# An expert loop moved from split fp32r products to plain fp32 products, with the first weight copied to a fixed buffer

## The chip, the cores and the metric

One core of one Trainium2 chip runs the whole program in one launch. The metric is the device time of an execution in microseconds (us); several executions were timed, and one more was taken by the hardware profiler.

## What is computed

The reference is one layer on a batch of 8 x 256 rows of 128: cross attention on 1601 keys of 64, then a feed-forward block with a shared part (128 to 512 to 128) and a routed part with 8 experts of the same size, of which each row uses two. The part that the change touches is this:

```python
probs = jax.nn.sigmoid(flat @ router_w.T)
scores, idx = jax.lax.top_k(probs, TOPK)
w = scores / (jnp.sum(scores, axis=-1, keepdims=True) + 1e-06)
...
h = jnp.maximum(jnp.einsum('td,edh->teh', flat, ew1) + eb1[None, :, :], 0.0)
eo = jnp.einsum('teh,eho->teo', h, ew2) + eb2[None, :, :]
routed = jnp.einsum('teo,te->to', eo, comb)
return shared + routed.reshape(b, s, -1)
```

## The kernel before

Every engine has its own instruction stream, written out by hand; semaphores join them. Four stages follow one another.

**Attention** takes the 8 batches in turn (the loop of `tensor` at L830). For each half batch PE makes scores (L744), DVE takes row maxima (L1038, L1041), ACT the exponentials (L576, L578), PE turns the probabilities (L762), ACT and DVE copy them out (L586, L1049), and PE multiplies them with the values (L779). Beside it DVE and POOL prepare the routing, and POOL writes each row twice into `xs_d` in DRAM, sorted by expert, with indirect DMAs (L468). In the first four batches ACT also rounds two experts' weights a batch to fp32r (`weights_hi`, L571) and the shared first weight (L636), and POOL subtracts, to have the low half (`split_weights`, L419, and L511). SP brings the weights in the same four batches (L330, L331), after the keys.

**Shared part**: 16 steps of `up` (three fp32r products of 128x512, L878 to L880), `relu_shared` on ACT (L652) and `down` three steps behind (four plain fp32 products of 128x128, L891). PE's instructions of `down(13)` to `down(15)` come after the loop (L926). Meanwhile DVE works out which expert each tile belongs to (L1204 to L1224; semaphores `starts` and `tables`), and SP fills gaps and then loads the first tiles (L374, L384).

**Expert loop**: 39 tiles of up to 128 sorted rows, each for one expert. The expert number is only known at run time, so each engine reads it from a packed table once for six tiles (`experts`, L299) and holds it in registers; addresses into `W`, `b1B` and `b2B` are computed from it. A tile goes through these steps, spread over four rounds of `cycle`:

- PE turns the tile's 128 rows (L935); ACT scales them and rounds to fp32r (L669), DVE makes the low half (L1232).
- PE multiplies with the first weight in three fp32r products of 128x512 (high by high, low by high, high by low: L944 to L946), the rows held stationary.
- DVE adds the bias (L1247). The result has rows on the partitions, so PE turns it in four pieces (L954); ACT applies the relu and rounds (L677), DVE makes the low half (L1251).
- PE multiplies with the second weight: per quarter one product over both halves of the weight (L962) and one with the low half of the activations (L964), eight in all.
- ACT scales the high-by-low part (L683) and the second bias (L679), POOL adds the two (L544), DVE scales the rest and adds (L1243), POOL writes the tile out with an indirect DMA (L538).

SP refills a ring of ten tile buffers (L384). **The end** reads the two expert rows of each input row back, adds them on DVE and stores.

## Time and profile before

| what | us |
|---|---|
| median of three executions | 268.85 |
| lowest, highest | 267.53, 268.95 |
| the profiled execution, its own time | 270.13 |
| its span in the trace | 268.2 |
| PE busy in the span | 231.5 |
| DVE, POOL, ACT busy | 190.0, 156.0, 150.5 |

The span is what the trace covers, from the first to the last recorded work; the rest of the execution's own time, 1.9 us, lies around it. PE is TensorE's matmul row and PEld its weight loads, which overlap. A matmul's recorded duration includes its way through the array, so for a stream of them the distance from start to start is what counts. The granted clock is 1.00 at 2.4 GHz.

### The profile page before, as it was taken

Reading aid. Unit: us, or ns where it says so; the run is one execution under the profiler, and the core shown is the slowest. Engines: PE = TensorE matmul, PEld = TensorE weight load, DVE = VectorE, ACT = ScalarE, POOL = GpSimd, SP = SyncE. Lnnn points to the kernel's source line nnn. Section 1 sums busy time; section 2 is a strip of 40 time slices with the busy share of each in tenths; the row PEclk is TensorE's granted clock in tenths of the full one; section 3 lists DMA queues with packets and bytes.
Section 4 is the critical chain, followed back from the end, with each engine's and each line's share of the span. In section 5 each row is a group of like instructions: output and inputs, shape, how many; then the busy total and the mean of one; then the engine's idle time right before and its main releaser. Section 6 shows DMA issues by size and latency. Waiting matters only on the chain.

```text
span 268.2 us, 5532 instructions
## 1 busy us (share of the span) xinstructions
PE 231.5 (86%) x1561; PEld 178.0 (66%) x1561; DVE 190.0 (71%) x573; ACT 150.5 (56%) x344; POOL 156.0 (58%) x258
## 2 busy tenths in 40 slices
PE   1778699999999999886999998999999999999400
PEld 1545365665757575654678886899899989988300
DVE  1699557588989797856466614888898889888225
ACT  1228777969575756570243332776666767776200
POOL 3721988597986858284475500466666666666600
PEclk9999899999999999997799999999999999999855
DMA  6996008080323112110471312122222222211067
GB/s 200 335 282 216 4 1 262 22 275 8 117 50 116 49 52 56 48 42 18 144 306 42 102 45 60 40 62 61 62 62 63 76 58 67 60 43 33 29 218 262
DMA packets 23838, 27.13 MB, mean 101 GB/s; under 512 B 4033, under 2 KB 18194, under 8 KB 23682
## 3 DMA queue, kind: packets, MB, share of 16 engines
q1 hardware_dynamic: 20724, 20.91, 25.6%
q0 software_dynamic: 2272, 4.72, 5.1%
q10 hardware_dynamic: 814, 1.15, 1.2%
q8 instruction: 14, 0.23, 0.4%
q14 instruction: 14, 0.11, 0.2%
HBM read 19.92 MB, written 6.85 MB: 100 GB/s over the span
## 4 chain that ended last, share of the span: by engine, by line
PE 71%; DVE 9%; POOL 5%; ACT 5%; DMA 4%; issue 3%; ACTq 0%; SPq 0%; DVEq 0%; POOLq 0%
PE ps L779 9%; PE ps L744 9%; PE ps L962 8%; PE ps L954 6%; PE ps L891 6%; PE ps L762 6%; PE ps L944 3%; PE ps L964 3%; PE ps L946 3%; PE ps L945 3%; PE ps L712 2%; DMA eo<-expert_out_scratch 2%; DVE mx L1038 2%; POOL expert_out_scratch L538 2%; PE ps L935 2%
## 5 line engine op out<-in xcount | busy, mean ns | idle before, releaser
L538 POOL DMA_INDIRECT expert_out_scratch<-ysw,xg x39 | 38.3, 983 | 27.1 <-DVE ysw L1243 27.1
L468 POOL DMA_INDIRECT sorted_scratch<-yr,sloti x32 | 31.6, 986 | 22.6 <-DVE sloti L1125 14.9
L962 PE MATMUL ps<-W,hh 128*128 x156 | 41.4, 342 | 0.7 <-DVE hl L1251 0.7
L677 ACT ACTIVATE hh<-ps 128x512 fp32r<-128x512 f32 x39 | 23.4, 599 | 23.8 <-PE ps L954 23.7
L964 PE MATMUL ps<-W,hl 128*128 x156 | 34.7, 223 | 0.0
L744 PE MATMUL ps<-cT,q 64*128 64x512 f32 (+2 forms) x128 | 29.4, 569 | 3.3 <-ACT probs L576 3.1
L762 PE MATMUL ps<-ident,probs 128*128 128x128 f32 x208 | 30.4, 279 | 1.7 <-ACT pT L586 1.7
L962 PEld LDWEIGHTS ps<-W,hh 128*128 128x128 f32 x156 | 29.5, 189 | 1.3 <-issue 1.3
L964 PEld LDWEIGHTS ps<-W,hl 128*128 128x128 f32 x156 | 29.9, 192 | 0.0
L779 PE MATMUL ps<-pT,cpv 128*64 128x256 f32 (+1 forms) x208 | 29.8, 413 | 0.0
L586 ACT COPY pT<-ps 128x512 f32<-128x512 f32 (+2 forms) x48 | 23.4, 548 | 10.5 <-PE ps L762 10.3
L544 POOL TENSOR_TENSOR ylb<-ylo,b2w 128x128 f32<-128x128 f32 x39 | 18.1, 463 | 19.1 <-ACT ylo L683 17.8
L1038 DVE TENSOR_REDUCE mx<-ps 128x1 f32<-128x1024 f32 x16 | 19.5, 1222 | 11.9 <-PE ps L744 11.9
L762 PEld LDWEIGHTS ps<-ident,probs 128*128 128x128 f32 x208 | 22.6, 142 | 7.8 <-issue 7.5
L1251 DVE SCALAR_TENSOR_TENSOR hl<-ps,hh 128x512 fp32r<-128x512 f32 x39 | 26.7, 685 | 0.6 <-ACT hh L677 0.5
L1247 DVE TENSOR_TENSOR rl<-ps,b1B 128x512 f32<-128x512 f32 x39 | 26.5, 680 | 0.6 <-PE ps L946 0.6
L954 PE MATMUL ps<-ident,rl 128*128 128x128 f32 x156 | 23.5, 273 | 0.2
L954 PEld LDWEIGHTS ps<-ident,rl 128*128 128x128 f32 x156 | 19.3, 140 | 5.7 <-DVE rl L1247 0.7
L419 POOL TENSOR_TENSOR W<-Wraw,W 128x256 fp32r<-128x256 f32 x32 | 22.3, 739 | 0.9 <-ACT W L571 0.9
L744 PEld LDWEIGHTS ps<-cT,q 64*128 64x128 f32 x128 | 12.0, 200 | 16.2 <-issue 10.6
L779 PEld LDWEIGHTS ps<-pT,cpv 128*64 128x64 f32 (+1 forms) x208 | 15.6, 147 | 10.7 <-issue 3.4
L576 ACT ACTIVATE probs<-ps,nbias 128x1024 f32<-128x1024 f32 x16 | 18.0, 1126 | 6.6 <-DVE nbias L1042 6.6
(191 smaller groups left out, 523.1 us busy)
## 6 DMA issues: line engine op xcount, KB each, us to landing
Wraw<-in_L_ffn_ew_dram SPq DMA_DIRECT2D x16, 256.0 KB, 5.6
craw<-in_ctx_dram SPq DMA_DIRECT2D x8, 384.0 KB
cpv<-in_ctx_dram SPq DMA_DIRECT2D x8, 384.0 KB
xg<-sorted_scratch SPq DMA_DIRECT2D x39, 66.0 KB, 1.9
b1B<-in_L_ffn_eb_dram SPq DMA_DIRECT2D x1, 2048.0 KB, 7.1
eo<-expert_out_scratch SPq DMA_DIRECT2D x4, 256.0 KB, 4.7
eo<-expert_out_scratch ACTq DMA_DIRECT2D x4, 256.0 KB, 5.1
out_dram<-xa SPq DMA_DIRECT2D x4, 256.0 KB, 2.3
```

The source lines that it names most:

```text
L468: gp.indirect_dma_start(xs_d, bass.IndirectOffsetOnAxis(sloti[b % 2][:, s, k:k + 1], 0), yr[b % YB][:, s, k, :], None).then_inc(sorted_in[ ...
L538: gp.indirect_dma_start(eo_d, bass.IndirectOffsetOnAxis(xg[t % XG][:, DST:DST + 1].bitcast(U32), 0), ysw[t % YW][:], None).then_inc(scatte ...
L586: a.copy(pT[b % 2][:, SLOT0[n]:SLOT0[n + 1], s * P:(s + 1) * P], PT[n % 2][:, 0:len(TURNS[n]) * P].rearrange("p (a b) -> p a b", b=P)).the ...
L744: mm(ps[:, 2 * c + h, d0:d0 + w], q[b % 2][r, s * P:(s + 1) * P], cT[b % 2][r, c0:c0 + w], start=True, stop=True).then_inc(s_done, 1)
L762: last = tr(PT[n % 2][:, a * P:(a + 1) * P], probs[s][:, h, c0:c0 + P], ident[:])
L779: last = mm(PV[n % 2], cpv[b % 2][0:r, j, :], pT[b % 2][0:r, n, :], start=(n < 2), stop=(n >= NKT - 2))
L954: last = tr(ps[:, 3 + t % 2, j * P:(j + 1) * P], rl[t % 2][:, j * P:(j + 1) * P], ident[:])
L962: mm(ps[:, 5 + t % 2, 0:2 * D].rearrange("p (a d) -> p a d", a=2), hh[t % 2][:, k], W[:, :, e[-2], w], start=(j == 0), stop=False)
L964: last = mm(ps[:, 5 + t % 2, 0:D], hl[t % 2][:, k], W[:, 0, e[-2], w], start=False, stop=(j == HB - 1))
L1038: ch.step(v.tensor_reduce(m[:, 0:1], SA, XY, ALU.max, negate=True))
L1247: v.tensor_tensor(rl[i % 2][:], ps[:, 1 + i % 2, :], b1B[:, e[0], :], ALU.add).then_inc(tup_out, 1)
L1251: v.scalar_tensor_tensor(out=hl[t % 2][:], in0=ps[:, 3 + t % 2, :], scalar=0.0, in1=hh[t % 2][:].bitcast(F32), op0=ALU.max, op1=ALU.subtra ...
```

## The change

The expert weights stay in plain fp32 in one buffer `W`, loaded by DMA; their roundings on ACT and subtractions on POOL go. The shared first weight is rounded on POOL instead of ACT. Four small turns on PE at the first batch put the first bias on the partitions (`bT`), and the 2 MB load of `b1B` goes.

In the expert loop DVE copies the tile's first weight (128x512) from `W` to one of three fixed buffers `w1`. PE holds a quarter of it stationary and moves the turned rows past it, in plain fp32: the hidden activations come out with the hidden dimension on the partitions, as the second product wants them. ACT adds the bias and applies the relu on two quarters, DVE on the other two. The second product is four plain fp32 products. DVE adds the scaled second bias itself, so POOL only issues the indirect DMA. The first two rounds of the loop are interleaved with the last three `down` steps of the shared part.

```diff
-        W = sb("W", [P, 2, E, 2 * H], F32R)
+        W = sb("W", [P, E, 2 * H])
+        bT = sb("bT", [P, HB, E])
+        tx = [sb(f"tx{i}", [P, P]) for i in range(2)]
+        w1 = [sb(f"w1{i}", [P, H]) for i in range(3)]
+        hT = [sb(f"hT{i}", [P, HB, P]) for i in range(2)]
...
# sync
+            nc.sync.dma_start(b1_s[:], eb1).then_inc(rest_in, 16)
-            nc.sync.dma_start(b1B[:], eb1.partition_broadcast(P)).then_inc(bias_in, 16)
...
# gpsimd
-                if b < 4:
-                    split_weights(2 * b)
-                    split_weights(2 * b + 1)
+                if b == 0:
+                    pool.wait_ge(sw_in, 32)
+                    gp.tensor_copy(Ws[:, 0, :], Wsraw[:, 1, :]).then_inc(w_hi, 1)
+                    pool.wait_ge(w_hi, 1)
+                    gp.tensor_tensor(Ws[:, 1, :], Wsraw[:, 1, :], Ws[:, 0, :].bitcast(F32), ALU.subtract).then_inc(w_split, 1)
...
+            for t in range(SLT):
+                pool.wait_ge(ty_out, t + 1)
+                gp.indirect_dma_start(eo_d, bass.IndirectOffsetOnAxis(xg[t % XG][:, DST:DST + 1].bitcast(U32), 0),
+                                      ysw[t % YW][:], None).then_inc(scattered[t % YW], 16)
...
# scalar
-                if b == 0:
-                    act.wait_ge(sw_in, 32)
-                    a.copy(Ws[:, 0, :], Wsraw[:, 1, :]).then_inc(w_hi, 1)
-                if b < 4:
-                    weights_hi(2 * b)
-                    weights_hi(2 * b + 1)
...
             def cycle(i, e):
+                if there(i):
+                    act.wait_ge(tx_full, i + 1)
+                    wait(act, tup_full, 2 * (i - 1))
+                    a.activation(tx[i % 2][:], ps[:, 7 * (i % 2), 0:P], ACT.Copy, scale=cols[:, NW:NW + 1]).then_inc(tx_out, 1)
                 if there(i - 1):
                     t = i - 1
+                    act.wait_ge(tup_full, 2 * t + 1)
+                    wait(act, td_full, t - 1)
+                    for j in range(2):
+                        last = a.activation(hT[t % 2][:, j, :], ps[:, 1 + 2 * (t % 2), j * P:(j + 1) * P], ACT.Relu,
+                                            bias=bT[:, j, bass.ds(e[-1], 1)])
+                    last.then_inc(thA_out, 1)
+                    wait(act, ty_out, t - 2)
+                    a.activation(b2w[t % 3][:], b2B[:, e[-1], :], ACT.Copy, scale=xg[t % XG][:, WT:WT + 1]).then_inc(b2w_out, 1)
...
# tensor
+                    for j in range(HB):
+                        tr(ps[:, 6, (j + 1) * E:(j + 2) * E], b1_s[:, j * P:(j + 1) * P], ident[0:E, 0:E])
...
             def cycle(i, e):
                 if there(i):
+                    pe.wait_ge(xg_in[i % XG], 16 * (i // XG + 1))
+                    wait(pe, tx_out, i - 1)
+                    tr(ps[:, 7 * (i % 2), 0:P], xg[i % XG][:, 0:D], ident[:]).then_inc(tx_full, 1)
                 if there(i - 1):
                     t = i - 1
+                    pe.wait_ge(tx_out, t + 1)
+                    pe.wait_ge(w1_out, t + 1)
                     for j in range(HB):
+                        if j == 0:
+                            wait(pe, thA_out, t - 1)
+                        if j == 2:
+                            wait(pe, thB_out, t - 1)
+                            if t == 1:
+                                pe.wait_ge(shared_out, NC - 1)
+                        last = mm(ps[:, 1 + 2 * (t % 2) + j // 2, (j % 2) * P:(j % 2 + 1) * P],
+                                  w1[t % 3][:, j * P:(j + 1) * P], tx[t % 2][:], start=True, stop=True)
+                        if j % 2 == 1:
+                            last.then_inc(tup_full, 1)
                 if there(i - 2):
                     t = i - 2
                     wait(pe, ty_out, t - 1)
+                    if t == 0:
+                        pe.wait_ge(shared_out, NC)
                     for j in range(HB):
+                        if j == 0:
+                            pe.wait_ge(thA_out, t + 1)
+                        if j == 2:
+                            pe.wait_ge(thB_out, t + 1)
+                        last = mm(ps[:, 5 + t % 2, 0:D], hT[t % 2][:, j, :], W[:, e[-2], H + j * P:H + (j + 1) * P],
+                                  start=(j == 0), stop=(j == HB - 1))
                     last.then_inc(td_full, 1)
...
+            e0 = experts(pe, 0)
+            down(SH - 3)
+            cycle(0, window(e0, 0))
+            down(SH - 2)
+            cycle(1, window(e0, 1))
+            down(SH - 1)
+            slot_tiles(pe, cycle, e0, 2)
...
# vector
                     ch.step(v.tensor_copy(rwTh[:], ps[:, 6, 0:E]))
+                    v.tensor_copy(bT[:], ps[:, 6, E:(HB + 1) * E].rearrange("p (j e) -> p j e", e=E))
...
+            def stage(i, e):
+
+                wait(dve, tup_full, 2 * (i - 2))
+                v.tensor_copy(w1[i % 3][:], W[:, e, 0:H]).then_inc(w1_out, 1)
...
             def cycle(i, e):
+                if i >= 2 and there(i):
+                    stage(i, e[0])
                 if there(i - 3):
                     t = i - 3
+                    dve.wait_ge(td_full, t + 1)
+                    dve.wait_ge(b2w_out, t + 1)
                     if t >= YW:
                         dve.wait_ge(scattered[t % YW], 16 * (t // YW))
                     v.scalar_tensor_tensor(out=ysw[t % YW][:], in0=ps[:, 5 + t % 2, 0:D], scalar=xg[t % XG][:, WT:WT + 1],
+                                           in1=b2w[t % 3][:], op0=ALU.mult, op1=ALU.add).then_inc(ty_out, 1)
                 if there(i - 1):
                     t = i - 1
+                    dve.wait_ge(tup_full, 2 * t + 2)
+                    wait(dve, td_full, t - 1)
+                    for j in range(2, HB):
+                        last = v.tensor_scalar(hT[t % 2][:, j, :], ps[:, 2 + 2 * (t % 2), (j - 2) * P:(j - 1) * P],
+                                               bT[:, j, bass.ds(e[-1], 1)], 0.0, ALU.add, ALU.max)
+                    last.then_inc(thB_out, 1)
...
+            e0 = experts(dve, 0)
+            stage(0, e0[0])
+            stage(1, e0[1])
+            add_shared(1)
+            add_shared(2)
+            cycle(1, window(e0, 1))
+            add_shared(3)
+            slot_tiles(dve, cycle, e0, 2)
```

## Rows read from the trace of the kernel before

**Rows 1.** The page's first part: busy time, share of span, instructions.

```profile
PE 231.5 (86%) x1561; PEld 178.0 (66%) x1561; DVE 190.0 (71%) x573; ACT 150.5 (56%) x344; POOL 156.0 (58%) x258
```

**Rows 2.** Busy by stretch: window, length; PE, PEld, DVE, ACT, POOL; clock, DMA, GB/s.

```profile
169.50:240.00 70.50, 70.41 (x521) 63.93 (x520) 61.17 (x130) 49.33 (x130) 46.49 (x65) 1.00 0.21 59
```

**Rows 3.** Timeline of PE in the expert loop: start, length, engine, line, operation.

```profile
173.70 0.29 PE L935 MATMUL ps<-ident,xg 128*128 128x128 f32 x1
173.75 0.48 PE L944 MATMUL ps<-W,txh 128*128 x1
...
174.53 0.60 PE L954 MATMUL ps<-ident,rl 128*128 128x128 f32 x4
174.89 0.37 PE L962 MATMUL ps<-W,hh 128*128 x1
...
175.85 0.29 PE L935 MATMUL ps<-ident,xg 128*128 128x128 f32 x1
...
214.97 0.29 PE L935 MATMUL ps<-ident,xg 128*128 128x128 f32 x1
215.31 0.49 PE L944 MATMUL ps<-W,txh 128*128 x1
```

**Rows 4.** Timeline of weight loads, last four down steps of the shared part.

```profile
159.11 3.65 PEld L891 LDWEIGHTS ps<-w2s,sh 128*128 128x128 f32 x32 [0.24 <-issue]
162.68 0.25 PEld L935 LDWEIGHTS ps<-ident,xg 128*128 128x128 f32 x2
```

**Rows 5.** ACT's groups by line and form: busy us, mean ns; idle before, releaser.

```profile
L669 ACT ACTIVATE txh<-ps,cols 128x128 fp32r<-128x128 f32 x39 | 14.1, 362 | 6.7 <-PE ps L935 4.7 <-issue 2.0
L679 ACT ACTIVATE b2w<-b2B,xg 128x128 f32 x39 | 15.3, 393 | 0.0
```

**Rows 6.** DVE copies by form, and L1247's register work (min/median/max ns).

```profile
L1149 DVE CAST onesR<-ones 128x128 fp32r<-128x128 f32 x1 | 0.2, 218 | 0.0
L1150 DVE CAST run<-runi 128x8 fp32r<-128x8 f32 x1 | 0.2, 160 | 0.0
L1049 DVE COPY pT<-ps 128x384 f32<-128x384 f32 x8 | 4.4, 555 | 5.2 <-PE ps L762 4.8
...
L1247 DVEq FUSED_REGOPS  x39: 119/155/199, 165.3 to 246.9; - x39
```

**Rows 7.** Timeline of DVE and SP: the expert table, and the first tile loads.

```profile
151.29 0.15 DVE L1224 TENSOR_TENSOR expert_of<-epack 1x7 int32<-1x7 f32 x1
...
158.64 5.03 SPq L384 DMA_DIRECT2D xg<-sorted_scratch  x5
```

**Rows 8.** End of the expert loop, timeline of PE, DVE and POOL.

```profile
250.98 0.22 PE L964 MATMUL ps<-W,hl 128*128 x1
...
253.27 0.35 DVE L1243 SCALAR_TENSOR_TENSOR ysw<-ps,xg,ylb 128x128 f32<-128x128 f32 x1 [1.79 <-POOL ylb L544]
253.90 0.98 POOL L538 DMA_INDIRECT expert_out_scratch<-ysw,xg  x1 [0.66 <-DVE ysw L1243]
```

**Rows 9.** Chain that ended last, first batch: start, length, engine, tile, line.

```profile
26.51 1.89 ACT W L571 x2
28.40 0.50 ACT pT L586
...
29.59 0.57 DVE pT L1049
```

**Rows 10.** DVE timeline, and busy by stretch, just behind it.

```profile
28.57 0.21 DVE L1042 TENSOR_SCALAR nbias<-mx 128x1 f32<-128x1 f32 x1
...
31.00:34.50 3.50, 3.50 (x12) 1.50 (x11) 1.79 (x3) 0.73 (x3) 3.50 (x6) 0.54 0.02 5
```

**Rows 11.** DVE lines beside POOL (min/median/max ns), POOL's DMA beside the second.

```profile
L1029 DVE TENSOR_TENSOR xv<-xn,vB x8: 394/395/1014, 13.8 to 102.5; 128x256 f32<-128x256 f32 x8
...
L1083 DVE TENSOR_SCALAR yr<-xa,mv,rstd x4: 407/409/412, 130.9 to 138.5; 128x256 f32<-128x256 f32 x4
...
138.39 1.00 POOL L468 DMA_INDIRECT sorted_scratch<-yr,sloti  x1 [0.31 <-issue]
```

More of the change, by code:

```diff
@@ L192, in xattn_moe_kernel @@
         rw_s = sb("rw_s", [E, D])
+        b1_s = sb("b1_s", [E, H])
+        bT = sb("bT", [P, HB, E])
         bvB = sb("bvB", [P, D])
@@ L252, in xattn_moe_kernel @@
         cpv_in = [sem("cpv_in0"), sem("cpv_in1")]
-        sw_in, w_in = sem("sw_in"), [sem(f"w_in{e}") for e in range(E)]
+        sw_in, w_in = sem("sw_in"), sem("w_in")
         consts = sem("consts")
@@ L300, in experts, with window, slot_tiles @@
             return {f: eng.snap((v // 8 ** (f + 2)) % 8 if f > -2 else v % 8, min_val=0, max_val=E - 1) for f in range(-2, G)}
-        def slot_tiles(eng, cycle):
+        def window(e, n):
+            return {-2: e[n - 2], -1: e[n - 1], 0: e[n]}
+        def slot_tiles(eng, cycle, e, n0):
             for h in range(SLG):
-                e = experts(eng, h)
                 for n in range(G):
-                    cycle(G * h + n, {-2: e[n - 2], -1: e[n - 1], 0: e[n]})
+                    if G * h + n >= n0:
+                        cycle(G * h + n, window(e, n))
+                if h + 1 < SLG:
+                    e = experts(eng, h + 1)
         def expert_rows(b):
@@ L412, in _ @@
             gp.memset(mhalf[:], -0.5).then_inc(consts, 1)
-            def split_weights(e):
-                pool.wait_ge(w_hi, e + 2)
-                for a in range(4):
-                    w = slice(a * H // 2, (a + 1) * H // 2)
-                    last = gp.tensor_tensor(W[:, 1, e, w], Wraw[:, 1, e, w], W[:, 0, e, w].bitcast(F32), ALU.subtract)
-                last.then_inc(w_split, 1)
             def over_rows(col):
@@ L531, in _ @@
             sort_rows(B - 1)
-            def cycle(i, e):
-                if there(i - 3):
-                    t = i - 3
-                    pool.wait_ge(ty_out, t + 1)
-                    gp.indirect_dma_start(eo_d, bass.IndirectOffsetOnAxis(xg[t % XG][:, DST:DST + 1].bitcast(U32), 0),
-                                          ysw[t % YW][:], None).then_inc(scattered[t % YW], 16)
-                if there(i - 2):
-                    t = i - 2
-                    pool.wait_ge(ty_half, t + 1)
-                    wait(pool, ty_out, t - 1)
-                    gp.tensor_tensor(ylb[t % 2][:], ylo[t % 2][:], b2w[t % 2][:], ALU.add).then_inc(ty_bias, 1)
-            for i in range(SLT + 3):
-                cycle(i, None)
+            for t in range(SLT):
+                pool.wait_ge(ty_out, t + 1)
+                gp.indirect_dma_start(eo_d, bass.IndirectOffsetOnAxis(xg[t % XG][:, DST:DST + 1].bitcast(U32), 0),
+                                      ysw[t % YW][:], None).then_inc(scattered[t % YW], 16)
         @block.scalar
@@ L566, in queries @@
                 a.activation(q[b % 2][:], MJ, ACT.Identity, bias=bqk[:, 0:1]).then_inc(q_out, 1)
-            def weights_hi(e):
-                act.wait_ge(w_in[e], 32)
-                a.copy(W[:, 0, e, :], Wraw[:, 1, e, :]).then_inc(w_hi, 1)
             def exps(g):
@@ L924, in _ @@
                     places(B - 1)
-            for n in range(SH - LAG, SH):
-                down(n)
-            pe.wait_ge(w_split, E + 1)
-            def tile_xT(i):
-                pe.wait_ge(xg_in[i % XG], 16 * (i // XG + 1))
-                wait(pe, txl_out, i - 1)
-                tr(ps[:, 7 * (i % 2), 0:P], xg[i % XG][:, 0:D], ident[:]).then_inc(tx_full, 1)
             def cycle(i, e):
-                if there(i + 1):
-                    tile_xT(i + 1)
                 if there(i):
-                    pe.wait_ge(txl_out, i + 1)
-                    wait(pe, tup_out, i - 1)
-                    y = ps[:, 1 + i % 2, :]
-                    mm(y, txh[i % 2][:], W[:, 0, e[0], 0:H], start=True, stop=False)
-                    mm(y, txl[i % 2][:], W[:, 0, e[0], 0:H], start=False, stop=False)
-                    mm(y, txh[i % 2][:], W[:, 1, e[0], 0:H], start=False, stop=True).then_inc(tup_full, 1)
+                    pe.wait_ge(xg_in[i % XG], 16 * (i // XG + 1))
@@ L955, in cycle @@
-                    last.then_inc(th_full, 1)
+                        if j == 0:
[6 more added lines that the diff above has]
+                                  w1[t % 3][:, j * P:(j + 1) * P], tx[t % 2][:], start=True, stop=True)
```

88 lines of the change are left out of this document (18 added, 70 removed).

## The prediction

> **What bounds the kernel now.** I began with busy times. PE leads with 231.5 of 268.2 us, then DVE with 190.0 [rows 1]. A share over the whole span says little, so I took the busy times by stretch: in the expert loop, from 169.5 to 240 us, PE is busy 70.41 of 70.50 us at a granted clock of 1.00 (2.4 GHz), DVE 61.17, ACT 49.33, POOL 46.49 [rows 2]. The timeline of PE gives the price of a tile: from L935 to the next L935, 173.70 to 175.85, are 2.15 us. Inside it the three wide products take 0.78 us (173.75 to 174.53), the four turns 0.36 (to 174.89), the eight products with the second weight 0.96, and the turn of the rows hardly shows, 0.05 [rows 3]. Where the engines read the next six experts the gap from L935 to L944 is 0.34 instead of 0.05 us, so 0.29 us is lost there, six times in the loop [rows 3].
>
> POOL is close behind: its DMA takes 0.98 us, and its chain (DMA, sum, DVE's scaling, DMA) also closes only once a tile. It shows at the end, where PE's last product starts at 250.98 and POOL's last DMA only at 253.90 [rows 8]. What follows that DMA (its landing, the read back, the sums, the stores) the change leaves alone.
>
> **PE's part of the loop.** A tile has now 16 recorded products. The new tile has one turn and eight plain fp32 products. The shared part shows what such a product costs: its last four down steps are 16 of them, recorded as 32 loads and matmuls, two each, and their weight loads start at 159.11 with the next line's at 162.68. That is 3.57 us for 32, or 0.1116 us a record and 0.223 a product [rows 4]. It is the same form, 128x128 by 128x128, with another stationary operand for each. So the new tile is 17 records, 1.90 us, against 2.15. Part by part: up goes from 0.78 to 0.89 (dearer), down from 0.96 to 0.89, the turn of the rows from 0.05 to 0.11, and the four other turns, 0.36, go. The gain is the turning, not the arithmetic.
>
> The Trainium skill, page "FP8 and Floating Point Precision", section "TensorE Precision Notes", says that true FP32 makes four passes through the array. It speaks against the change; counted on the wide products of [rows 3] (0.78 for three of 512 columns, so four of them would be 1.04), up would cost 1.04 and not 0.89, and the sum would be 39 x 0.15 = 5.9 us worse. The row of a whole plain product, 0.223, is nearer, and I go by it.
>
> **The whole loop.** down(13) would begin at 159.11 + 8 x 0.1116 = 160.0. From there PE has 24 records of down, 39 turns, and twice 39 x 8 records: 687, or 76.7 us, to 236.7. The six reads of experts cost 6 x 0.29 = 1.7; the first read now stands ahead of down(13), 0.2 by my estimate, as PE's queue runs ahead of the array. Last start near 238.5, end 238.75 with a record's length of 0.29 [rows 3]. Nothing waits in the fill: the table is there at 151.4, the first tile is asked for at 158.64, one a microsecond after it [rows 7], and PE wants them at 160.9 and 162.2. ACT reads the table between two relus of the shared part, DVE copies two first weights and adds the shared sums ahead of the need: PE's down(0) comes at 165.0, the last shared sum some 0.9 us after down(15) ends at 163.9. Behind the last product DVE's scaling and POOL's start cost 0.63 (253.27 to 253.90), so POOL's last DMA starts near 239.4 instead of 253.90 [rows 8]: 14.5 us earlier.
>
> **What must hide under 1.90 us a tile.** ACT: one scaling, two relus with bias, the bias row. With 0.362 for three of them and 0.393 for the last it is 1.48 [rows 5]. DVE: the copy, the scaling 0.35, two relus, which I price as the scaling [rows 8]. The copy of 128x512 from SBUF to SBUF is not in the trace. From below, 0.218 is the copy of 128 elements; from above, 555 ns for 384 out of PSUM makes 0.69 for 512. The slope between 8 and 128 elements within SBUF, 58 ns for 120, gives 0.40, and I take it, as the same memory [rows 6]. So DVE has 1.45, at most 1.74. Addresses from registers take 0.155 each on its sequencer [rows 6], three instead of one; two more, not hidden, would make 1.76 to 2.05. POOL has only its DMA, 0.98 [rows 8]. The waits have a whole round to spare: `w1` has three buffers, the second product comes one round after the relus, and in front of `down` there is the next tile's `up`, 0.89. If that cover were gone, each relu (0.36) would stand on PE's path. SP loads a tile per microsecond and ten ahead, so a faster loop does not outrun it.
>
> **Attention.** In the first batch the chain runs through ACT's roundings, 1.89 us for the last two, then the probabilities' copy at 28.40, then DVE's at 29.59 [rows 9]. Without them ACT would copy at once, but DVE is busy with the maxima until 28.78 [rows 10] and is late next: its copy starts at 28.78 instead of 29.59, a gain of 0.8 us, not 1.9. Later roundings and all of POOL's subtractions are off the path. Against it stands one more small DVE copy ahead of the second maxima: 0.2 us from L1150's 0.16 [rows 6]. The four small turns on PE and the extra load fall in PE's wait for the exponentials and before the waits that need them: nothing. Together 0.6 us, between nothing and 1.9.
>
> Right behind it PE runs at a granted clock of 0.54 from 31.0 to 34.5 us, after a stretch with pauses [rows 10]. With shorter pauses the clock may stay up: half of 3.5 us at most, some 1.6. I leave it out of the sum and keep it as a case.
>
> **Sum.** 14.5 + 0.6 = 15.1 us. Against the profiled execution's 270.13 that is 255.0; the median of the runs stands 1.28 lower, so 268.85 - 15.1 = 253.7. A measurement here can tell about 0.5%, 1.3 us.
>
> **Rivals.**
> The clock stays up in the second batch: 1.6 less, 252.1. For it speaks that the pause goes; against, that DVE still holds PE back.
>
> DVE becomes the bound: its upper sum of 1.74 with register work in the open, 2.0 to 2.2. At 2.1 it is 38 x 0.20 = 7.7 us more, 261.4. Against it: one such address was hidden so far, and DVE had only 61 of 70.5 us.
>
> The copy collides with POOL's DMA and the time gets worse. L1029, which reads two tensors from SBUF, took 1014 ns once beside POOL's subtractions, 395 otherwise [rows 11]. If the copy waits out a whole DMA, 0.98, and then takes 0.69, DVE has 0.98 + 0.69 + 3 x 0.35 = 2.72 us, and 38 x 0.82 = 31 us more give 285. It decides from a round of 2.30 on, where 38 x 0.40 eats the gain. Against it: L1083 takes 407 to 412 ns, with POOL's DMA beside it or without (138.39) [rows 11]. The Trainium skill, page "SBUF — State Buffer", section "Who interferes with whom", has DVE's two-port copies and GpSimd lock each other out; the row of L1083 shows no such wait, which is why its chance stays small.
>
> It saves no PE time: if a record cost what one costs now on average (2.15 / 16 = 0.134), 17 would be 2.28, 14.5 us more, 268.2: no change. Against it is [rows 4].
>
> **Chances.** Forecast 0.60; clock 0.20; DVE bound 0.10; no PE time saved 0.05; collision 0.05. Faster 0.90, within 0.5% 0.05, slower 0.05. The range leaves out the last three, 0.20. Below: the clock case, and the reads of experts hidden (1.7), 250.4. Above: attention gains nothing (0.6), and each record costs 0.120, as the eight with the second weight do now (0.96 / 8) [rows 3], 687 x 0.0084 = 5.8 more: 260.1, taken as 260.0.
>
> **What would show it.** Right: start to start of PE's turns 1.90 us with PE without gaps, 8 + 8 + 1 records; POOL's last DMA near 238.8 (239.4 less 0.6); ACT's first pT copy of the second batch at once behind the one before. Wrong: DVE without idle time and a `w1` copy over 0.85 us, PE waiting for `w1` or `hT`; records further apart than 0.120; a granted clock below 1.00 in the loop. A gain under 8 us would say that PE is no longer what sets the pace.

## The result, and the profile after

The changed kernel takes 254.66 us (median of 4 runs, 253.08 to 256.75), beside 268.57 for the kernel before on the same chip: a ratio of 0.946 [0.941, 0.951]. The forecast was 253.7 in a range of 250.4 to 260.0. The profiled execution took 253.94 us by its own time, with a span of 252.2, where the one of before had 270.13 and 268.2. Its own time lies 0.7 below the median of its runs; that of before lay 1.28 above. The sum was made in profiled time and came to 255.0, so by the traces it promised 1.1 us too little. Against the median of the runs it promised 1.0 too much: 253.7, and 254.66 was measured.

The page of the changed kernel, busy times and costliest groups (columns as in [rows 1] and [rows 5]):

```profile
PE 219.2 (87%) x1604; PEld 174.5 (69%) x1604; DVE 164.7 (65%) x574; ACT 133.0 (53%) x335; POOL 115.5 (46%) x188
...
L531 POOL DMA_INDIRECT expert_out_scratch<-ysw,xg x39 | 37.3, 957 | 50.3 <-DVE ysw L1213 50.0
...
L1220 DVE TENSOR_SCALAR hT<-ps,bT 128x128 f32<-128x128 f32 x78 | 23.8, 347 | 25.9 <-PE ps L915 25.4
...
L646 ACT ACTIVATE tx<-ps,cols 128x128 f32<-128x128 f32 x39 | 14.3, 367 | 16.1 <-PE ps L903 16.1
...
L1202 DVE COPY w<-W 128x512 f32 x39 | 18.4, 473 | 3.9 <-issue 3.8
```

PE is still first, and what the others wait for inside the loop is PE: DVE's relus for L915, ACT's scaling for L903. POOL waits 50.0 us for DVE's scaled rows, which are there late because PE's products are.

Busy times by stretch of the changed kernel, the expert loop (columns as in [rows 2]):

```profile
170.00:235.00 65.00, 65.00 (x585) 65.00 (x584) 43.53 (x136) 43.79 (x138) 33.16 (x35) 1.00 0.25 67
```

PE is busy all the time at a granted clock of 1.00, DVE only 67% of it. At 1.90 us a tile the stretch holds 34.3 tiles, so DVE has 1.27 us of work in each and ACT 1.28.

PE's timeline of one tile in that stretch (start, duration, idle time before in brackets if there is any):

```profile
197.55 0.27 PE L903 MATMUL ps<-ident,xg 128*128 128x128 f32 x1
197.65 1.06 PE L915 MATMUL ps<-tx,w 128*128 128x128 f32 x8
198.55 1.06 PE L929 MATMUL ps<-W,hT 128*128 x8
199.44 0.27 PE L903 MATMUL ps<-ident,xg 128*128 128x128 f32 x1
```

From turn to turn are 1.89 us, against 2.15 in [rows 3]: 8 + 8 + 1 records, without a gap. The entry into the loop on the same engine:

```profile
157.17 0.49 PE L862 MATMUL ps<-sb2hl,onesR 2*128 2x512 f32 x1
157.59 2.05 PE L864 MATMUL ps<-w2s,sh 128*128 128x128 f32 x16
160.06 0.33 PE L903 MATMUL ps<-ident,xg 128*128 128x128 f32 x1 [0.41 <-DMA xg<-sorted_scratch]
160.22 1.06 PE L864 MATMUL ps<-w2s,sh 128*128 128x128 f32 x8
...
163.01 0.27 PE L903 MATMUL ps<-ident,xg 128*128 128x128 f32 x1
163.12 1.06 PE L915 MATMUL ps<-tx,w 128*128 128x128 f32 x8
164.33 1.15 PE L929 MATMUL ps<-W,hT 128*128 x8 [0.15 <-issue]
165.32 0.27 PE L903 MATMUL ps<-ident,xg 128*128 128x128 f32 x1
```

and its end, on PE and POOL:

```profile
234.46 2.06 PE L929 MATMUL ps<-W,hT 128*128 x16
...
236.18 0.96 POOL L531 DMA_INDIRECT expert_out_scratch<-ysw,xg  x1 [0.82 <-DVE ysw L1213]
237.44 0.96 POOL L531 DMA_INDIRECT expert_out_scratch<-ysw,xg  x1 [0.30 <-issue]
```

**Where the 16.0 us of span went.** I cut both traces at two places. The mark is the start of the last bias product of the shared part: 157.17 here (L862, above) and 158.69 before, 0.42 ahead of the first shared product in [rows 4]. The other is the start of POOL's last DMA: 237.44 here, 253.90 in [rows 8]. So 1.52 us come from ahead of the mark, the loop went from 95.21 to 80.27, which is 14.94, and the stretch behind POOL's last DMA grew from 14.30 to 14.76, which takes 0.46 back. That last stretch lay between 14.5 and 15.0 in all the kernels below, whatever was edited, so I read nothing into it. The table uses the same cuts for all of them (us, of the profiled execution):

| kernel | mark | loop | median of the runs | ratio to before |
|---|---|---|---|---|
| before | 158.69 | 95.21 | 268.57 | |
| changed | 157.17 | 80.27 | 254.66 | 0.946 [0.941, 0.951] |
| a_four_turns | 156.97 | 95.87 | 269.93 | 1.000 [0.995, 1.004] |
| a_round_back | 157.39 | 80.17 | 255.71 | 0.952 [0.946, 0.957] |
| a_copy_twice | 155.02 | 79.76 | 253.94 | 0.947 [0.940, 0.953] |
| a_copy_after_scale | 157.27 | 80.05 | 254.07 | 0.946 [0.938, 0.955] |
| a_no_bias_turns | 155.95 | 80.01 | 252.45 | 0.943 [0.934, 0.953] |
| a_downs_first | 154.89 | 81.20 | 254.73 | 0.951 [0.941, 0.961] |
| a_again | 157.49 | 80.21 | 254.05 | 0.949 [0.942, 0.955] |
| b_no_pool_sum | 157.75 | 92.81 | 266.42 | 0.988 [0.981, 0.994] |
| b_1turn | 157.41 | 93.91 | 268.04 | 0.996 [0.991, 1.001] |
| b_1turn_nosum | 157.33 | 86.19 | 259.97 | 0.965 [0.961, 0.969] |
| b_round_later | 158.26 | 95.19 | 270.86 | 1.013 [1.005, 1.021] |

Names with a_ are edits of the changed kernel, names with b_ of the kernel before.

### The profile page after: what moved, and what is told of

It is laid out like the page before. It is cut to its first block, busy times and chain, and to the rows that moved or that the text cites. A ratio compares the mean times of both kernels' runs of the same rounds, so it can differ in the third digit from the quotient of the medians.

```text
span 252.2 us, 5624 instructions
## 1 busy us (share of the span) xinstructions
PE 219.2 (87%) x1604; PEld 174.5 (69%) x1604; DVE 164.7 (65%) x574; ACT 133.0 (53%) x335; POOL 115.5 (46%) x188
## 4 chain that ended last, share of the span: by engine, by line
PE 70%; DVE 9%; DMA 7%; SPq 3%; POOL 3%; ACT 3%; issue 3%; ACTq 0%; POOLq 0%; DVEq 0%
PE ps L915 14%; PE ps L929 14%; PE ps L750 10%; PE ps L715 10%; PE ps L733 6%; PE ps L864 3%; PE ps L683 3%; DVE mx L1010 2%; DMA eo<-expert_out_scratch 2%; DMA craw<-in_ctx_dram 2%; PE ps L903 2%; DVE pT L1021 2%; POOL sorted_scratch L463 2%; SPq L376 2%; DVE mx L1013 1%
## 5 line engine op out<-in xcount | busy, mean ns | idle before, releaser
L929 PE MATMUL ps<-W,hT 128*128 x312 | 41.3, 276 | 0.2 <-issue 0.2
L915 PE MATMUL ps<-tx,w 128*128 128x128 f32 x312 | 41.2, 275 | 0.0
L1220 DVE TENSOR_SCALAR hT<-ps,bT 128x128 f32<-128x128 f32 x78 | 23.8, 347 | 25.9 <-PE ps L915 25.4
L929 PEld LDWEIGHTS ps<-W,hT 128*128 128x128 f32 x312 | 38.0, 192 | 0.4 <-issue 0.3
L915 PEld LDWEIGHTS ps<-tx,w 128*128 128x128 f32 x312 | 37.9, 192 | 0.0
L652 ACT ACTIVATE hT<-ps,bT 128x128 f32<-128x128 f32 x78 | 24.4, 363 | 11.3 <-PE ps L915 11.3
L1010 DVE TENSOR_REDUCE mx<-ps 128x1 f32<-128x1024 f32 x16 | 19.5, 1221 | 12.0 <-PE ps L715 12.0
L646 ACT ACTIVATE tx<-ps,cols 128x128 f32<-128x128 f32 x39 | 14.3, 367 | 16.1 <-PE ps L903 16.1
L1202 DVE COPY w<-W 128x512 f32 x39 | 18.4, 473 | 3.9 <-issue 3.8
L864 PEld LDWEIGHTS ps<-w2s,sh 128*128 128x128 f32 x128 | 16.2, 192 | 1.7 <-issue 1.0
L864 PE MATMUL ps<-w2s,sh 128*128 128x128 f32 x128 | 17.1, 278 | 0.0
```

The lines of the kernel that those rows point to most:

```text
L652: last = a.activation(hT[t % 2][:, j, :], ps[:, 1 + 2 * (t % 2), j * P:(j + 1) * P], ACT.Relu, bias=bT[:, j, bass.ds(e[-1], 1)])
L864: last = mm(ps[:, 4 + c % 2, t * P:(t + 1) * P], sh[j][:, t * P:(t + 1) * P], w2s[:, j, :], start=False, stop=(j == HB - 1 and t == CH // ...
L915: last = mm(ps[:, 1 + 2 * (t % 2) + j // 2, (j % 2) * P:(j % 2 + 1) * P], w1[t % 3][:, j * P:(j + 1) * P], tx[t % 2][:], start=True, stop= ...
L929: last = mm(ps[:, 5 + t % 2, 0:D], hT[t % 2][:, j, :], W[:, e[-2], H + j * P:H + (j + 1) * P], start=(j == 0), stop=(j == HB - 1))
L1010: ch.step(v.tensor_reduce(m[:, 0:1], SA, XY, ALU.max, negate=True))
L1220: last = v.tensor_scalar(hT[t % 2][:, j, :], ps[:, 2 + 2 * (t % 2), (j - 2) * P:(j - 1) * P], bT[:, j, bass.ds(e[-1], 1)], 0.0, ALU.add, A ...
```

## The experiments

**1. Do PE's records set the pace, and were the four turns the gain?** First the four turns given back to PE in the changed kernel, from the third tile on, into PSUM that nothing reads:

```diff
                     wait(pe, tx_out, i - 1)
+                    if i >= 2:
+                        for j in range(4):
+                            tr(ps[:, 7 * (i % 2), (1 + j % 3) * P:(2 + j % 3) * P], xg[i % XG][:, 0:D], ident[:])
```

> The changed kernel with four more 128x128 turns on PE in each tile from the third on, their results not used. Theory 1 (PE's records set the pace of the changed loop, 0.1116 us each): 37 x 4 x 0.1116 = 16.5 us more than the changed kernel, 270 to 272 us, and a tile of 2.34 us. Theory 2 (another engine or a ring of waits sets the 1.90 us): less than 8 us more.

The loop took 95.87 us, 15.6 more than the changed kernel's 80.27. PE's timeline of this kernel, four extra turns (L905) and the tile's own (L906):

```profile
199.99 0.60 PE L905 MATMUL ps<-ident,xg 128*128 128x128 f32 x4
200.42 0.27 PE L906 MATMUL ps<-ident,xg 128*128 128x128 f32 x1
200.53 1.06 PE L918 MATMUL ps<-tx,w 128*128 128x128 f32 x8
201.43 1.06 PE L932 MATMUL ps<-W,hT 128*128 x8
...
202.32 0.38 PE L905 MATMUL ps<-ident,xg 128*128 128x128 f32 x2
```

A tile is 2.33 us. Four turns add 0.44 to the 1.89, 0.11 each, which is a full record, so PE's records hold the changed loop. That no other engine is as close behind, this edit alone does not show; for DVE point 3 does. It also does not follow that taking the turns away from the kernel before would have given as much; that needs edits of that kernel.

**2. The kernel before, without its turns or its sum.** b_1turn turns one of the four blocks of hidden activations and keeps POOL's sum:

```diff
-                    for j in range(HB):
+                    for j in range(HB if t < 2 else 1):
                         last = tr(ps[:, 3 + t % 2, j * P:(j + 1) * P], rl[t % 2][:, j * P:(j + 1) * P], ident[:])
```

b_no_pool_sum leaves POOL's sum, and with it the second bias, out and keeps the turns (DVE takes `ylo` where it took `ylb`, and ACT waits for DVE's scaling before it writes `ylo` anew):

```diff
-                if there(i - 2):
-                    t = i - 2
-                    pool.wait_ge(ty_half, t + 1)
-                    wait(pool, ty_out, t - 1)
-                    gp.tensor_tensor(ylb[t % 2][:], ylo[t % 2][:], b2w[t % 2][:], ALU.add).then_inc(ty_bias, 1)
...
-                                           in1=ylb[t % 2][:], op0=ALU.mult, op1=ALU.add).then_inc(ty_out, 1)
+                                           in1=ylo[t % 2][:], op0=ALU.mult, op1=ALU.add).then_inc(ty_out, 1)
```

and b_1turn_nosum does both.

> The kernel before without POOL's sum of the scaled part and the second bias (DVE adds ACT's part directly; the second bias is left out of the result). Theory 1 (PE's records alone set 2.14 us a tile): only the end moves, where POOL's last DMA stood 2.9 us behind PE's last product and would stand 1 us behind: 2 us less, 266 to 267. Theory 2 (the ring of POOL's DMA, POOL's sum and DVE's scaling set the 2.14 us, and the change's gain is its removal): 6 us less or more.

> The kernel before with one of the four turns of the hidden activations a tile from the third tile on (the other three quarters keep old values) and without POOL's sum (and without the second bias). Theory 1 (turning was the dear part of PE's loop): 37 x 3 x 0.09 to 0.112 = 10 to 12.4 us less, and 2 at the end, so 254 to 257. Theory 3 (DVE, busy 2.06 us a tile before, is next at 2.0 us a tile or more, so that dropping turns alone could not have brought the gain): 5 us less at most beside the 2 at the end, 261 or more.

> The kernel before with one of the four turns a tile from the third tile on, and POOL's sum kept (three quarters of the hidden activations keep old values). Without POOL's sum as well it took 86.2 us from the shared part's last bias product to POOL's last DMA, the kernel before 95.2. Theory 1 (the ring of POOL's DMA, POOL's sum and DVE's scaling closes in 2.14 us, as PE's records did): 94 to 95.2, no gain. Rival (the ring has slack): 88 to 90.

The loop lost 2.40 us without the sum, 1.30 without three turns, and 9.02 without both; the parts don't add up to the whole. The timeline of b_1turn, POOL and DVE's scaling, shows why:

```profile
199.90 0.98 POOL L538 DMA_INDIRECT expert_out_scratch<-ysw,xg  x1 [0.67 <-DVE ysw L1243]
...
200.92 0.47 POOL L544 TENSOR_TENSOR ylb<-ylo,b2w 128x128 f32<-128x128 f32 x1
...
201.42 0.35 DVE L1243 SCALAR_TENSOR_TENSOR ysw<-ps,xg,ylb 128x128 f32<-128x128 f32 x1
...
202.05 0.98 POOL L538 DMA_INDIRECT expert_out_scratch<-ysw,xg  x1 [0.67 <-DVE ysw L1243]
```

and DVE and PE's weight loads a tile earlier:

```profile
197.13 0.35 DVE L1243 SCALAR_TENSOR_TENSOR ysw<-ps,xg,ylb 128x128 f32<-128x128 f32 x1 [0.34 <-POOL ylb L544]
...
198.00 0.68 DVE L1251 SCALAR_TENSOR_TENSOR hl<-ps,hh 128x512 fp32r<-128x512 f32 x1
...
198.81 0.19 PEld L962 LDWEIGHTS ps<-W,hh 128*128 128x128 f32 x1 [0.44 <-issue]
```

Read it as a ring: POOL's DMA (0.98), its sum (0.47), DVE's scaling (0.35), and with the gaps between them the next DMA 2.15 us after the first. The sum needs POOL, which is in its DMA; the next DMA needs the scaling, which needs the sum. PE, with 13 records to do instead of 16, comes to wait for this ring through DVE: DVE waits 0.34 us for the sum before its scaling, makes `hl` only behind it (until 198.68), and PE's next load for the second product (L962) follows 0.13 later. So the kernel before had two bounds of one length, PE at 2.15 and the ring at 2.15, and taking three turns away moved the time by no more than the measurement can tell, 0.996 [0.991, 1.001]. In b_1turn all of POOL's DMAs in the loop start 2.14 or 2.15 us apart, also where the experts are read; in the kernel before those tiles took 2.2 to 2.5. That is the 1.30.

With both gone the tiles come every 1.96 and 1.81 us in turn, four of each six, and the two at which the experts are read take 2.1 to 2.3. In b_1turn_nosum, 170 to 225 us (columns as in [rows 2]):

```profile
170.00:225.00 55.00, 54.41 (x360) 45.41 (x359) 50.24 (x113) 42.15 (x112) 26.60 (x28) 1.00 0.24 67
```

DVE is busy 50.24 of 55 us, with its two passes of 512 elements, 0.68 each. PE has 54.41, but its 13 records a tile need only some 1.8 us, and of DVE's few pauses most are for ACT's `txh` (3.9 us in 13 times), which comes straight from PE's turn of the rows. So DVE has hardly less to do in a tile than PE; which of the two, and which single wait, makes one tile 1.96 and the next 1.81 the trace does not name, and no edit lightened DVE alone. The change shortens all three at once: PE by the turns, the ring by the sum, which is folded into DVE's scaling, DVE by half of the relus, which go to ACT. That the first two were both needed is shown; that DVE's relief was needed too is read from the busy times.

**3. The copy: what it costs, and POOL's DMA.** The copy twice a tile, the first one into buffers that nothing reads:

```diff
                 wait(dve, tup_full, 2 * (i - 2))
+                v.tensor_copy(w1x[i % 3][:], W[:, e, 0:H])
                 v.tensor_copy(w1[i % 3][:], W[:, e, 0:H]).then_inc(w1_out, 1)
```

and, in another kernel, the copy put behind the scaling of the same cycle:

```diff
-                if i >= 2 and there(i):
-                    stage(i, e[0])
                 if there(i - 3):
...
                                            in1=b2w[t % 3][:], op0=ALU.mult, op1=ALU.add).then_inc(ty_out, 1)
+                if i >= 2 and there(i):
+                    stage(i, e[0])
```

> The changed kernel with the first weight copied twice a tile on DVE, first to a buffer that nobody reads. Theory 1 (PE sets 1.90 us, DVE has 0.5 us a tile to spare; it was busy 43.5 of 65 us): within 1 us of the changed kernel. Rival (DVE was nearly the bound, register work is in the open): 3 us more or above. If DVE's copy waits for POOL's DMA: single copies of over 0.6 us among those of 0.42.

> The changed kernel with DVE's weight copy behind its scaling instead of ahead of it, so that POOL's DMA is released just before the copy starts. If copy and DMA lock each other out, one of the two is late: either the copy is 0.42 us throughout and the gap from the scaling's start to POOL's DMA grows from 0.61 us to 0.75 or more, or copies of up to 1.2 us appear. If they don't, 0.42 us and 0.61 us everywhere. The time stays within 1 us in both, as DVE and POOL have slack.

Neither moved the loop: 79.76 and 80.05 against 80.27. DVE has 0.4 us and more to spare in each tile. But the copies are not all alike. In the changed kernel, POOL's DMA and DVE's copy:

```profile
195.18 0.96 POOL L531 DMA_INDIRECT expert_out_scratch<-ysw,xg  x1 [1.46 <-DVE ysw L1213]
...
195.73 0.63 DVE L1202 COPY w<-W 128x512 f32 x1
...
196.89 0.96 POOL L531 DMA_INDIRECT expert_out_scratch<-ysw,xg  x1 [0.76 <-DVE ysw L1213]
...
197.51 0.56 DVE L1202 COPY w<-W 128x512 f32 x1
...
199.39 0.42 DVE L1202 COPY w<-W 128x512 f32 x1
```

The DMAs end at 196.14 and 197.85; the copies at 195.73 and 197.51, which began before, both come out 0.22 behind that. The one at 199.39 begins late in the DMA that runs from 198.60 to 199.56, needs its own 0.42 and is through 0.25 behind the end. In a_copy_twice, DVE and POOL:

```profile
204.44 0.41 DVE L1203 COPY w1x<-W 128x512 f32 x1
204.77 0.64 DVE L1204 COPY w<-W 128x512 f32 x1
...
204.23 0.96 POOL L532 DMA_INDIRECT expert_out_scratch<-ysw,xg  x1 [1.46 <-DVE ysw L1215]
```

The first copy starts 0.2 us after the DMA, is over 0.34 before its end and is not held up; the second, which would have ended with the DMA at 205.19, ends at 205.41, again 0.22 behind it. In a_copy_after_scale each copy starts ahead of the DMA (201.69 against 202.05), and all 39 take nearly the same:

```profile
L1202 DVE COPY w<-W x39: 416/417/428, 151.4 to 232.0; 128x512 f32 x39
```

The DMA starts 0.63 after the scaling there, 0.60 to 0.63 in the changed kernel, so it is not held up either. So the two do get in each other's way, at the DMA's end, and it costs a copy 0.2 us at most (the longest copy of the changed kernel took 0.64). The other way round it costs POOL less: in a_copy_twice the DMA at 185.23, beside two copies of which the second ends at 186.13, ends at 186.26 and takes 1.03 instead of 0.96. The collision rival needed 0.98. The row of L1083, on which the prediction set its small chance, could not have shown this: that instruction starts at 138.5 and takes 0.41, and POOL's DMA beside it runs from 138.39 to 139.39 [rows 11], so it was over 0.5 before the DMA's end. The Trainium skill, page "SBUF — State Buffer", section "Who interferes with whom", says that a DVE copy in a two-port mode and a GpSimd instruction exclude each other for the whole instruction of whoever came first. By that the copy at 195.73 would have ended at 196.14 + 0.42 = 196.56 and the one at 204.44 at 205.19 + 0.42 = 205.61; they ended at 196.36 and 204.85. The measurement decides: this case shows an exclusion, but only at the DMA's end.

**4. The first batch.** The roundings and subtractions were put back into the changed kernel, into tensors that nothing reads; and, the other way round, the kernel before got them one batch later:

```diff
+                if b == 0:
+                    act.wait_ge(sw_in, 32)
+                    a.copy(Ws[:, 0, :], Wsraw[:, 1, :]).then_inc(w_hi, 1)
+                if b < 4:
+                    weights_hi(2 * b)
+                    weights_hi(2 * b + 1)
```

```diff
-                if b == 0:
+                if b == 1:
...
-                if b < 4:
-                    weights_hi(2 * b)
-                    weights_hi(2 * b + 1)
+                if 1 <= b < 5:
+                    weights_hi(2 * b - 2)
+                    weights_hi(2 * b - 1)
```

(POOL's `split_weights` moves with them in both, and so does the subtraction for the shared first weight. In a_round_back POOL's rounding of that weight goes back to ACT.)

> The changed kernel with the weight roundings put back on ACT and the subtractions on POOL, into a buffer that nobody reads. The prediction's working: they were worth 0.8 us in the first batch, so 0.8 us more. Rival, from the trace after, where the first batch's mark stands 1.3 us and the shared part's last up step 1.5 us earlier: 1.3 to 1.6 us more. Second rival: they were hidden, no change. The expert loop stays at 1.90 us a tile in all of them.

> The kernel before with the roundings and subtractions of the weights one batch later (batches 2 to 5 instead of 1 to 4), nothing else changed. Theory 1 (in the first batch they held ACT, hence PE, and the pause brought the half clock at 31 us): the first batch's PE mark (the 14 records of the values' product at 38.2 us) comes at 35.7, 2.5 us earlier, with the scores at 31 us in 1.66 instead of 3.0 us; the start of the last bias product of the shared part comes at 155 to 156.5 instead of 157.3 to 158.7. From there to POOL's last DMA 95.2 us as before. Rival (the roundings only move their cost to the next batches): the mark is early, but the shared part ends where it did, 158 us.

PE's timeline of the kernel before in the first two batches, where no row above reaches:

```profile
19.52 1.66 PE L744 MATMUL ps<-cT,q 64*128 64x512 f32 x8 [1.38 <-ACT probs L576]
...
29.03 0.90 PE L762 MATMUL ps<-ident,probs 128*128 128x128 f32 x5 [1.66 <-ACT pT L586]
30.29 0.63 PE L712 MATMUL ps<-ident,craw 128*128 128x128 f32 x4 [0.36 <-DVE pT L1049]
...
31.13 3.03 PE L744 MATMUL ps<-cT,q 64*128 64x512 f32 x8
```

of the changed kernel:

```profile
19.50 3.14 PE L715 MATMUL ps<-cT,q 64*128 64x512 f32 x8 [1.84 <-ACT probs L556]
...
29.23 0.90 PE L733 MATMUL ps<-ident,probs 128*128 128x128 f32 x5 [0.33 <-ACT pT L566]
30.61 0.63 PE L683 MATMUL ps<-ident,craw 128*128 128x128 f32 x4 [0.48 <-DVE pT L1021]
...
31.46 1.66 PE L715 MATMUL ps<-cT,q 64*128 64x512 f32 x8
```

of a_round_back:

```profile
30.59 0.90 PE L753 MATMUL ps<-ident,probs 128*128 128x128 f32 x5 [1.66 <-ACT pT L580]
31.86 0.63 PE L703 MATMUL ps<-ident,craw 128*128 128x128 f32 x4 [0.36 <-DVE pT L1042]
```

and of b_round_later, whose last line here is much later:

```profile
29.35 0.63 PE L713 MATMUL ps<-ident,craw 128*128 128x128 f32 x4 [0.80 <-DVE pT L1050]
...
95.80 0.62 PE L794 MATMUL ps<-ident,yr 128*128 128x128 f32 x2 [1.87 <-POOL yr L460]
```

With the roundings PE waits 1.66 us for ACT's `pT`, as it did before; without them 0.33, and the next wait, 0.48 to 0.84, is for DVE's `pT`. This is the step as forecast: what is late next is DVE. Where the clock is alike up to there (b_round_later and the kernel before, both 1.66 for the scores at 19.5) the turn of the second batch's context starts at 29.35 instead of 30.29: 0.9 us.

b_round_later did not keep it. It had its gain at 35.60 (the start of the group of 14 weighted sums, 38.18 in the kernel before, so 2.58 earlier), and it lost it again between 87.9 and 104.6, where that step takes 16.7 us and 13.3 before. In the step ahead of it, by the windows of b_round_later,

```profile
74.56:87.89 13.33, 13.18 (x94) 8.76 (x93) 11.53 (x39) 10.46 (x23) 12.29 (x21) 1.00 0.25 74
```

POOL is busy 12.29 of 13.33 us, with the subtractions of the last two experts beside its row stores, where it had 9.41 in the same step before. It comes late to the next batch's rows, and PE waits 1.87 us for its `yr` (L460, above). Right behind that pause the granted clock is 0.57 from 95.4 to 99.0 us: the scores at 97.74 take 2.43 us instead of 1.66, and that is much of the rest of the 3.4. Its median is 1.3% above that of the kernel before, but the profiled execution shows no such loss (mark and loop in the table, span 268.1 against 268.2), so where it lies is not shown. In the kernel before, POOL's subtractions were off the path only as long as they ran early; in the changed kernel they are gone.

In a_round_back the roundings cost 1.2 us at the start of the second batch (31.86 against 30.61, both with slow scores at 19.5), and it keeps them through seven of the eight batches: its last group of 14 weighted sums, in the seventh, starts at 116.20, that of the changed kernel at 114.94. Its mark is only 0.2 later because it gains 1.0 on the way from there, by the clock. The stretch from 116 to 140 us of the changed kernel, and of a_round_back:

```profile
116.00:140.00 24.00, 20.40 (x124) 15.10 (x119) 12.30 (x70) 8.19 (x17) 14.18 (x24) 0.86 0.15 50
```

```profile
116.00:140.00 24.00, 20.50 (x131) 14.85 (x129) 13.41 (x78) 9.47 (x21) 15.16 (x25) 0.93 0.14 50
```

So the roundings would have cost the changed kernel some 1.2 us; that the ratios to before, 0.952 and 0.946, overlap in their intervals is no sign against it, as the clock takes and gives as much.

**5. The turns of the bias, the order at the loop's start, and the changed kernel once more.** a_no_bias_turns leaves out PE's four small turns and DVE's copy of them; a_downs_first runs all shared products ahead of the first two tiles:

```diff
-                    for j in range(HB):
-                        tr(ps[:, 6, (j + 1) * E:(j + 2) * E], b1_s[:, j * P:(j + 1) * P], ident[0:E, 0:E])
...
-                    v.tensor_copy(bT[:], ps[:, 6, E:(HB + 1) * E].rearrange("p (j e) -> p j e", e=E))
+                    v.memset(bT[:], 0.0)
```

```diff
             down(SH - 3)
-            cycle(0, window(e0, 0))
             down(SH - 2)
-            cycle(1, window(e0, 1))
             down(SH - 1)
+            cycle(0, window(e0, 0))
+            cycle(1, window(e0, 1))
```

> The changed kernel without the four small turns of the first bias on PE in the first batch (the bias is set to zero, so it is left out of the result). In the traces so far the kernels with these turns run the second half batch's scores at half clock (3.14 us for 8 records from 19.5 us) and the kernels before don't (1.66 us), and it is the other way round at 31 us. Theory 1 (the turns move the stretch of low clock): scores at 19.5 us back to 1.66 us; the time 1.5 us less if the low stretch goes, unchanged if it comes back at 30 us. Theory 2 (the moved stretch has nothing to do with them): still 3.1 us at 19.5, time unchanged.

> The changed kernel with the last three down steps of the shared part ahead of the first two rounds of the expert loop instead of between them. Theory 1: PE has nothing to do between the turn of tile 0 and its first product while ACT copies (0.3 + 0.37 us), and down(0) waits for the hidden activations (about 1 us): 1 to 2 us more. In exchange the wait for the first tile (0.41 us in the trace after) is hidden. Rival (the interleaving buys nothing): within 0.5 us.

> The changed kernel once more, as it is, for another trace of its first batch. In 7 traces of kernels made from the changed one the scores at 31 us ran at full clock each time, and those at 19.5 us at half clock 4 times (3 times of 6 with the four small turns left in and nothing else changed ahead of them). If the stretch at 19.5 us is chance, either 1.66 or 3.1 us there, and the start of the last bias product of the shared part at 155 to 156 or at 157 us; from there to POOL's last DMA 80.0 to 80.3 us in both cases.

The turns of the bias cost nothing that shows: the second group of weighted sums, of 14, starts at 35.66 without them, and at 35.64 and 35.74 in a_downs_first and a_copy_twice, which have them and the same clock up to there. Their marks are 1 us earlier than its 155.95, and that is the clock behind 116 us again. I had put 0.2 on the copy.

Without the interleaving the loop is 0.9 us longer. PE's timeline of a_downs_first:

```profile
159.77 1.16 PE L915 MATMUL ps<-tx,w 128*128 128x128 f32 x8 [0.41 <-ACT tx L646]
...
162.98 1.15 PE L929 MATMUL ps<-W,hT 128*128 x8 [1.05 <-DVE xa L1103]
```

The shared products had covered ACT's first scaling, 0.41, and DVE's last sum of the shared part, 1.05; together 1.46. Less the 0.41 and 0.15 that the changed kernel loses at its first load and its first `down`, that is 0.90, near the 0.93 of the loops. The loops of the other edits that leave PE's work alone lie between 79.76 and 80.27.

a_again is the changed kernel itself in another program: 254.05, a loop of 80.21. Its scores at 19.5 took 2.58 us.

## Why the prediction was right, and its steps that missed

**The price of a record** held: 0.1116 from the shared part's products. Between the turn at 163.01 and the sixteen records at 234.46 lie 637 records (37 turns, 38 x 8 up, 37 x 8 down) in 71.45 us, 0.1122 each with all that was lost between them. From 165.32 to the last turn at 231.67 the tiles stand 1.89 or 1.90 apart, 1.896 in the mean, where 17 x 0.1116 is 1.897. For the changed kernel the turning carries the gain: given back, four turns lengthen the loop by 15.6 us, more than the 14.94 that were won (a_four_turns). The Trainium skill, page "FP8 and Floating Point Precision", section "TensorE Precision Notes", has true FP32 make four passes. Priced as in the forecast this would have made the loop 5.9 us longer than it is; two records of 0.112 for a product of 128 columns is what the rows show, and the same rows as before, [rows 4], had shown it. The passes are not what was off, but the 0.26 for one. The three wide products start at 191.37, 191.68 and 191.91 in the kernel before, and the turns behind them at 192.14: 0.31 for the first and 0.23 for each of the others, and four of 0.23 are 0.92, beside the 0.89 measured.

**The reads of experts** are the term mis-sized most: 6 x 0.29 + 0.2 = 1.9 us. The 637 records above would take 71.09 us at 0.1116, so everything lost in that stretch is 0.36 us, and it is lost in the first of its tiles, which is 2.31 us long (163.01 to 165.32) and holds the gap ahead of 164.33. By the program PE waits there for DVE's last shared sum, as it does in a_downs_first; in both it starts 0.29 after that sum's end. So the six reads behind it cost nothing that shows. I took the gap from [rows 3] as a price of the read in both loops; in the kernel before it was one, in the new loop it is not. Why, no run tells.

**"Nothing waits in the fill"** failed. PE waited for the first tile's load, 0.41 us, and the turn started 0.68 later than sixteen records after 157.59 would have it. The load was asked for at 157.27, PE was ready for it at 159.38, 2.1 us on, and it went on 2.8 after the asking, where the median landing on the profile's page is 2.0. The forecast had set the asking against the need (158.64 and 160.9, 2.3 us apart) and had put no time on the landing.

**The end of the loop** was counted as 0.25 + 0.63 after PE's last start. The last start is at 236.2, POOL's DMA at 237.44, so 0.3 more: with both last products back to back POOL is still in the DMA before, which ends at 237.14.

Together: 1.9 too much for the reads, 0.7 and 0.3 too little for fill and end, 0.4 for that first tile. The loop was forecast to give 14.5 and gave 14.94, so misses of nearly 2 us stood on one side and of 1.4 on the other; that they nearly cancelled was luck.

**What must hide under the tile** hid. The copy was put at 0.40, it takes 0.42 alone and 0.47 in the mean; the relus at 0.35 take 0.347. DVE's 1.45 and ACT's 1.48 were sums of single durations; by the windows it is 1.27 and 1.28, as two instructions in a row overlap (0.61 for two relus). The register work does not show in the pace.

**Attention and the clock.** The mechanism was right: 0.9 us in the first batch where 0.8 - 0.2 was forecast, and 1.2 where the scores at 19.5 us are slow (a_round_back against the changed kernel). The 0.2 for the small copy did not show. The clock case came true where it was looked for and was paid for elsewhere. From 31.0 to 34.5 us, where the clock was 0.54 [rows 10], it is 1.00, and the scores at 31 take 1.66 instead of 3.03 in the changed kernel and in all its edits. But in the profiled execution the scores at 19.50 now take 3.14 where they took 1.66 before, and everything behind is 1.2 us later (30.61 against 29.38 in a_downs_first, whose scores at 19.46 took 1.66). That is why 1.52 us came from ahead of the mark and not 0.9 + 1.6. In a_downs_first both are there: its group of 14 weighted sums starts at 35.64, 2.54 before the 38.18 of the kernel before. The forecast had 0.6 us from ahead of the mark, and 2.2 with its clock case; 1.52 came, because one slow stretch went and another came.

**The rivals.** DVE as the bound: no, a second copy a tile changed nothing. Collision: real, but 0.2 us. No PE time saved: no. What the forecast said of POOL, that its chain closes only once a tile, was weightier than it made of it: b_1turn shows that in the kernel before three turns less gave 1.30 us of loop while POOL's sum stayed, and 9.02 with the sum gone too. The sum's end was in the change, so the forecast of the time stands, but its sentence that the gain is the turning alone does not: it is the turning and the sum.

## What to carry to other kernels

Price a changed inner loop by the recorded instruction of the same form, not by one scaled from another form: 17 records at 0.1116 gave the tile to 0.01 us. Before a saving on the busiest engine is believed, close every ring that passes through the other engines (here POOL's DMA, its sum, DVE's scaling: 2.15 us, the same as PE) and see that the change shortens it too. For the first item of a loop, add the landing of its load to the time when it is asked for.

## What the runs showed of the hardware that was not expected

In one execution or another of nearly the same program, some 3 us at half the clock (nearly 7 in a_copy_after_scale) sit in one of two places of the first batches, or are missing. With roundings in the first batch one of the two (scores at 19.5 or at 31 us) was slow in all five kernels profiled so (before, b_no_pool_sum, b_1turn, b_1turn_nosum, a_round_back). Without them the one at 19.5 was slow in four (the changed kernel, a_four_turns, a_copy_after_scale, a_again), neither in four (a_no_bias_turns, a_copy_twice, a_downs_first, b_round_later), and the one at 31 never. PE waits 1.1 to 2.1 us for ACT ahead of the scores at 19.5; the longer waits went with the fall more often, without dividing the cases (the clock fell after 1.52 us in a_again and stayed up after 1.73 in b_1turn_nosum). No edit was aimed at this place, so whether the 1.2 us are paid in a given run is left open. They are 0.5% of the time: as much as the forecast took for the least that can be told.

A second such place lies in attention's last batch and divides all thirteen traces in two. From 116 to 140 us the granted clock is 0.86 in five (before, the changed kernel, a_four_turns, a_no_bias_turns, a_again) and 0.93 in the other eight. From the start of the last group of 14 weighted sums (113.72 to 117.09) to the mark the five take 42.2 to 42.6 us and the eight 41.1 to 41.2. So most of the spread in the table's marks is the clock, here or in the first batches, and not what the edits did. The kernel before and the changed kernel are both among the five, so only 0.2 of their difference of 1.52 arises in this stretch.

A plain fp32 product of 128x128 by 128x128 is two records, a weight load and a matmul each, at 0.112 us, and the turn of a 128x128 block is one: a turn costs half a product.
